# Attention stage: four small passes of VectorE given to ScalarE, and the first pair's keys computed ahead of the first distances

## The edit

Four passes of each group move from VectorE to ScalarE: the copy of the columns into the first layer norm, the normalisation of the rows of both layer norms, and the scaling by gamma and beta. ScalarE normalises as `rstd * x + nmr`, and VectorE makes the new 128x2 tile `nmr` (minus the mean, times `rstd`). VectorE's keys move up by one place: those of the first pair stand ahead of the first distances. The second shift now precedes the residual, and TensorE turns the second layer norm's rows back after the second pair's projections, not before. VectorE's step no longer normalises the second layer norm's rows at its end: ScalarE does it in the next step.

```diff
--- before.py
+++ after.py
@@ -1425,6 +1425,7 @@
         probT = sb("probT", [128, NHP, 128])
         vec = sb("vec", [128, NHP, M])
         y2 = sb("y2", [128, M])
+        nmr = [sb("nmr1", [128, NT]), sb("nmr2", [128, NT])]
 
         p_s = pb("p_s", (128, 2, 512))
         p_p = [pb("p_p0"), pb("p_p1")]
@@ -1439,6 +1440,7 @@
             sem("scores"), sem("r0"), sem("dist"), sem("min"), sem("low"), sem("shifted"), sem("exp"),
             sem("sum"), sem("inv"), sem("prob"))
         s_held = sem("pe_waits")
+        s_nmr = [sem("mean_rstd1"), sem("mean_rstd2")]
         s_pt, s_ptc, s_pv, s_vec, s_wo, s_res, s_y2, s_h = (
             sem("probT_made"), sem("probT"), sem("values"), sem("vec"), sem("out_product"), sem("x_kept"), sem("y2"),
             sem("h"))
@@ -1583,9 +1585,9 @@
                 pair(0)
                 if last:
                     apply(g - 1, 1 - s, 1)
+                pair(1)
                 if exists(g - 2):
                     ln2.to_columns(pe, g - 2)
-                pair(1)
                 if here:
                     scores(g, s, 1, lambda: pair(2))
                 else:
@@ -1640,6 +1642,24 @@
                     act.wait_ge(s_proj, 10 * g + 9 + t)
                     nc.scalar.copy(val[s][:, t, :], p_p[t][:, :]).then_inc(s_v, 1)
 
+            def copy_in(g):
+                act.wait_ge(ln1.s_t1, g)
+                nc.scalar.copy(by_position(ln1.hg[:, :]), columns(g)).then_inc(ln1.s_hg, 1)
+
+            def normalise(ln, which, g):
+                act.wait_ge(s_nmr[which], g + 1)
+                act.wait_ge(ln.s_t2, g)
+                for t in range(NT):
+                    last = nc.scalar.activation(ln.xn[:, t, :], ln.p_t[:, t * 128:(t + 1) * 128], ACT.Identity,
+                                                bias=nmr[which][:, t:t + 1], scale=ln.rstd[:, t:t + 1])
+                last.then_inc(ln.s_xn, 1)
+
+            def scale_y(g):
+                act.wait_ge(ln2.s_t2, g + 1)
+                if exists(g - 1):
+                    act.wait_ge(s_h, g)
+                nc.scalar.activation(y2[:, :], p_w[:, 0:M], ACT.Identity, bias=gb[:, 1:2], scale=gb[:, 0:1]).then_inc(s_y2, 1)
+
             def copy_x(g):
                 if exists(g - 1):
                     act.wait_ge(s_proj, 10 * g)
@@ -1685,11 +1705,17 @@
                 if last:
                     probs_out(g - 1, 1)
                 query(0)
+                if exists(g - 2):
+                    normalise(ln2, 1, g - 2)
                 if last:
                     vec_out(g - 1, 1)
                 if here:
                     exp(g, 0)
                 query(1)
+                if exists(g + 2):
+                    copy_in(g + 2)
+                if exists(g - 2):
+                    scale_y(g - 2)
                 query(2)
                 if here:
                     relu(g, 1)
@@ -1705,13 +1731,19 @@
                     vec_out(g, 0)
                 if ahead:
                     key_squares(g + 1, 1 - s, 1)
-
+                if exists(g + 2):
+                    normalise(ln1, 0, g + 2)
+
+            copy_in(0)
+            normalise(ln1, 0, 0)
+            copy_in(1)
             copy_x(0)
             for hp in range(NHP):
                 queries(0, 0, hp)
             for t in range(NT):
                 key_squares(0, 0, t)
             values_out(0, 0)
+            normalise(ln1, 0, 1)
             steps(act, body)
 
         @block.gpsimd
@@ -1795,59 +1827,61 @@
                 v.tensor_copy(x_res[s][:, :], ln1.xT[:, :]).then_inc(s_res, 1)
 
             def store_h(g):
-                dve.wait_ge(ln2.s_t2, g + 1)
-                v.tensor_scalar(y2[:, :], p_w[:, 0:M], gb[:, 0:1], gb[:, 1:2], ALU.mult, ALU.add).then_inc(s_y2, 1)
                 dve.wait_ge(s_y2, g + 1)
                 at = columns(g)
                 v.tensor_tensor(at, by_position(y2[:, :]), at, ALU.add).then_inc(s_h, 1)
 
+            def negative_mean(ln, which, g):
+                dve.wait_ge(ln.s_rstd, g + 1)
+                if exists(g - 1):
+                    dve.wait_ge(ln.s_xn, g)
+                v.scalar_tensor_tensor(nmr[which][:, :], ln.mv[:, :, 0], -1.0, ln.rstd[:, :], ALU.mult, ALU.mult)\
+                    .then_inc(s_nmr[which], 1)
+
             def body(g, s):
                 here, last, ahead = exists(g), exists(g - 1), exists(g + 1)
-                if exists(g + 2):
-                    ln1.copy_in(dve, g + 2, columns(g + 2), by_position)
                 def key(hp):
                     if ahead:
                         keys(g + 1, 1 - s, hp)
 
+                key(0)
+                if exists(g - 2):
+                    negative_mean(ln2, 1, g - 2)
                 if here:
                     distances(g, 0)
                     shift(g, 0)
-                key(0)
+                key(1)
                 if here:
                     probabilities(g, 0)
-                key(1)
+                key(2)
                 if exists(g - 2):
                     store_h(g - 2)
-                key(2)
                 if here:
                     distances(g, 1)
                 key(3)
+                if here:
+                    shift(g, 1)
                 if last:
                     residual(g - 1, 1 - s)
-                if here:
-                    shift(g, 1)
                 if exists(g + 2):
                     ln1.statistics(dve, g + 2)
                 if ahead:
                     keep(g + 1, 1 - s)
-                if exists(g + 2):
-                    ln1.normalise(dve, g + 2)
                 if here:
                     probabilities(g, 1)
+                if exists(g + 2):
+                    negative_mean(ln1, 0, g + 2)
                 if last:
                     ln2.statistics(dve, g - 1)
-                    ln2.normalise(dve, g - 1)
-
-            ln1.copy_in(dve, 0, columns(0), by_position)
+
             ln1.statistics(dve, 0)
-            ln1.normalise(dve, 0)
+            negative_mean(ln1, 0, 0)
             dve.wait_ge(s_const, CONST)
-            ln1.copy_in(dve, 1, columns(1), by_position)
             keep(0, 0)
             for hp in range(NHP):
                 keys(0, 0, hp)
             ln1.statistics(dve, 1)
-            ln1.normalise(dve, 1)
+            negative_mean(ln1, 0, 1)
             steps(dve, body)
     clear(nc, signals)
 
```

## What the kernel has to compute

```python
def _L1_attn_ref(h, Wq, Wkv, Wo, mu, gamma, beta):
    ...
    q = (h @ Wq).reshape(s, b, n, dh)
    k, v = jnp.split(h @ Wkv, 2, axis=-1)
    ...
    k0 = (k - mu[0]).transpose(2, 1, 0, 3)
    k1 = (k - mu[1]).transpose(2, 1, 0, 3)
    d0 = -scale / 2.0 * _sqdist(qt, k0)
    d1 = -1.5 * scale * _sqdist(qt, k1)
    score = jnp.maximum(d0, d1)
    score = score.transpose(2, 3, 1, 0)
    prob = jax.nn.softmax(score, axis=1)
    vec = jnp.einsum('ijbn,jbnd->ibnd', prob, v).reshape(s, b, n * dh)
    attn_out = vec @ Wo
    x = h + attn_out
    mean = jnp.mean(x, axis=-1, keepdims=True)
    var = jnp.mean(jnp.square(x - mean), axis=-1, keepdims=True)
    return (x - mean) / jnp.sqrt(var + LN_EPS) * gamma + beta
```

## Where the time went without the edit

| what | value |
|---|---|
| median of 3 runs | 2343.25 us (2341.45 to 2346.22) |
| the profiled execution, its own time | 2343.3 us |
| its span in the profile | 2341.5 us |
| mean granted TensorE clock | 0.93 |
| PE / DVE / ACT / POOL busy, share of span | 85% / 69% / 50% / 38% |
| first and last projection of the attention stage start at | 1438.0 and 1910.4 us |

### Profiler output for the unedited kernel

One profiled execution on the slowest core, in us unless ns is written; L12 is line 12 of the kernel. 1 busy time (PEld: TensorE's weight loads), 2 busy tenths in 40 slices (PEclk: granted clock), 3 DMA queues, 4 the chain that ended last, 5 costly groups with the idle time before them and its releaser, 6 DMA issues. The chain is left out here.

```text
span 2341.5 us, 46669 instructions
## 1 busy us (share of the span) xinstructions
PE 1994.6 (85%) x16679; PEld 1372.6 (59%) x16679; DVE 1609.0 (69%) x3576; ACT 1181.3 (50%) x1964; POOL 897.7 (38%) x748
## 2 busy tenths in 40 slices
PE   5899999879996899999999997988998884776760
PEld 4677888645553566666666664656666663554540
DVE  5526445457774888888888885777777775666663
ACT  2434334345552566667677674555555552652330
POOL 0000000024333577777787773000000002766772
PEclk9999999989997899999999998999999995778995
DMA  8851000069800100000000000000000003115544
GB/s 287 319 187 37 19 28 2 6 271 419 348 2 1 73 1 1 0 0 0 0 0 0 0 0 21 2 0 0 0 0 0 0 1 100 45 43 147 166 138 161
DMA packets 64714, 165.44 MB, mean 71 GB/s; under 512 B 12450, under 2 KB 43476, under 8 KB 55100
## 3 DMA queue, kind: packets, MB, share of 16 engines
q1 hardware_dynamic: 51580, 148.24, 17.8%
q0 software_dynamic: 7104, 12.71, 1.6%
q10 hardware_dynamic: 5888, 2.62, 0.4%
HBM read 68.62 MB, written 96.86 MB: 71 GB/s over the span
## 5 line engine op out<-in xcount | busy, mean ns | idle before, releaser
L1279 POOL TENSOR_TENSOR c_both<-c_hid 128x512 f32<-128x512 f32 x384 | 491.7, 1287 | 142.7 <-ACT c_hid L1252 105.1
L1252 ACT ACTIVATE c_hid<-c_scaled,c_b 128x1024 f32<-128x1024 f32 x384 | 437.0, 1150 | 171.1 <-DVE c_scaled L1326 156.1
L1326 DVE TENSOR_TENSOR c_scaled<-c_p_h,c_shares 128x1024 f32<-128x1024 f32 x384 | 454.8, 1217 | 79.1 <-PE c_p_h L1195 77.7
L1200 PE MATMUL c_p_o<-c_both,c_w 128*128 128x512 f32 x768 | 390.7, 591 | 0.0
L1193 PE MATMUL c_p_h<-c_x_hi,c_w_hi 128*128 128x512 f32 x384 | 290.8, 757 | 2.6 <-DVE c_w_lo L1349 2.6
L642 POOL TENSOR_TENSOR d_ln_rstd<-d_ln_var,d_ln_power 128x2 f32<-128x2 f32 x48 | 33.4, 696 | 478.2 <-DVE d_ln_var L638 478.2
L1200 PEld LDWEIGHTS c_p_o<-c_both,c_w 128*128 128x128 f32 x768 | 144.4, 188 | 35.5 <-issue 2.2
L1195 PE MATMUL c_p_h<-c_x_hi,c_w_lo 128*128 128x512 f32 x384 | 152.0, 396 | 0.0
L1194 PE MATMUL c_p_h<-c_x_lo,c_w_hi 128*128 128x512 f32 x384 | 151.8, 395 | 0.0
L247 POOL COPY a_work<-a_vec 128x64 f32<-128x64 f32 x4 | 1.2, 302 | 379.2 <-PE a_p_A L338 223.6
L2323 POOL DMA_INDIRECT e_again<-e_by,e_bid x126 | 127.0, 1008 | 50.6 <-issue 28.0
(11 more groups left out here) (323 smaller groups left out, 4500.5 us busy)
## 6 DMA issues: line engine op xcount, KB each, us to landing
slots<-b_blank SPq DMA_DIRECT2D x56, 1040.0 KB, 23.7
band_scratch<-a_work SPq DMA_DIRECT2D x16, 1024.0 KB, 5.5
a_work<-band_scratch SPq DMA_DIRECT2D x16, 1023.5 KB, 7.9
e_wb<-e_weights SPq DMA_DIRECT2D x63, 164.0 KB, 2.4
a_raw<-in_Wc SPq DMA_DIRECT2D x16, 512.0 KB, 4.5
e_xb<-slots SPq DMA_DIRECT2D x63, 130.0 KB, 2.2
e_yb<-e_again SPq DMA_DIRECT2D x12, 512.0 KB, 5.8
a_work<-in_x_tok SPq DMA_DIRECT2D x16, 256.0 KB, 3.1
```

The lines of the kernel that those rows point to most:

```text
L1200: nc.tensor.matmul(p_o[s][:, 0:N], w2[:, q, :], both[q % SLOTS][:, :], start=(q == 0), stop=(q == NQ - 1)).then_inc(s_down, 1)
L1252: nc.scalar.activation(hid[q % SLOTS][:, :, :], scaled[q % SLOTS][:, :, :], ACT.Gelu, bias=b1[:, q:q + 1]).then_inc(s_ge, 1)
L1279: nc.gpsimd.tensor_tensor(both[q % SLOTS][:, :], hid[q % SLOTS][:, 0, :], hid[q % SLOTS][:, 1, :], ALU.add).then_inc(s_bo, 1)
L1326: v.tensor_tensor(scaled[q % SLOTS][:, :, :], p_h[q % SLOTS][:, 0:N].unsqueeze(1).to_broadcast([128, 2, N]), shares[s][:, :, :], ALU.mult) ...
```

## Forecast, written ahead of the run

TensorE was taken to set the pace in the attention stage. 2.15 + 0.8 - 0.7, about 2.2 us per group, times some 22 groups gave 48 us, taken as 46: predicted 2297 us, range 2280 to 2322.

## On the chip

Change in run time: -2.5%.

The changed kernel takes 2287.8 us (median of 8 runs, 2284.7 to 2289.3) where the kernel before takes 2345.7 us beside it: ratio 0.9752, 95% interval 0.9741 to 0.9762, so 57.9 us or 2.5% less. The profiled execution took 2286.3 us, its span is 2284.3 us.

The account below looks back on a forecast made before the run.

Parts of the forecast that it names:

- The step that VectorE would end the first keys before TensorE needs them: VectorE's first key pass, ahead of the distances, starts about 1695.2 and ends about 1 us later, while TensorE still applies probabilities.
- The sum, 2.15 + 0.8 - 0.7 us per group: Attention stage: wait removed plus clock regained minus new waits on ScalarE, about 2.2 us per group.
- The first term, the wait: TensorE's idle time before the second pair's key product, 2.15 us per group, was to vanish.
- The second, the clock: TensorE's clock loss behind the stall, put at about 0.8 us per group, most of which was to vanish.
- the 0.7 us for new waits on ScalarE: New TensorE waits on ScalarE's normalisation and second query copy: 0.4 to 0.9 us per group allowed, 0.7 in the sum.
- the prediction's two times (1692.8 and 1692.2): ScalarE normalises the next rows only after the last key squares, near 1692.8; TensorE wants them about 1692.2.
- The exp in front of the second query copy: In ScalarE's queue exp now precedes the second query copy; expected as one source of new waits, no separate size.
- The two small terms of load: Per group, VectorE sheds about 2 us of 15.6 and ScalarE gets some 2 us on top of 11.1.
- The claim that VectorE doesn't become the limit: Attention stage: with about 2 us less of 15.6 per group, VectorE doesn't become the limit.

Follow-up runs that it names:

- three reductions: The changed kernel with three unused reductions over 128x512 (0.68 us each) on VectorE ahead of the first key pass: 2347.6 us, ratio 1.0004.
- with four: The changed kernel with four unused reductions over 128x512 (0.68 us each) on VectorE ahead of the first key pass: 2351.5 us, ratio 1.003.
- two unused reductions: The changed kernel with two unused reductions over 128x512 (0.68 us each) on VectorE ahead of the first key pass: 2312.3 us, ratio 0.9859.

## Looking back

### Why the prediction was right

The forecast was 2297 us, 46 less than before, with a range of 2280 to 2322; measured were 2287.8 us, 57.9 us less than the 2345.7 us of the kernel before. The direction and the mechanism held, the gain was put 12 us too low.

**The main cause.** In the attention stage TensorE waited 2.15 us in every group of positions until VectorE had read the first pair's keys out of PSUM, because the distances and the shift stood ahead of that pass, and in every second group it then ran at the lower clock. The change ends the wait: TensorE's idle time between 1480 and 1840 us fell from 36.7 to 4.7 us, and its granted clock rose from 0.96 to 1.00. With nothing but the new order of the keys the kernel took 2290.4 us, 55.8 of the 57.9 us. With unused work that made VectorE's first key pass end 2.7 us later, and nothing else moved in the changed kernel, it took 2351.5 us, the old time and a little more, though not by the same sum: the wait was 1.8 us and the clock low in one group of four.

**The step that VectorE would end the first keys before TensorE needs them** held: the pass ends at 1652.46 us and the product behind it starts at 1652.91 without a wait.

**The sum, 2.15 + 0.8 - 0.7 us per group.** A group took 20.50 us and takes 17.98, 2.52 us less. The first term, the wait, was right: 43.3 / 20 = 2.17 us per group, now 0.0. The second, the clock, follows from the timeline of the kernel before. In three groups in a row the second pair's key product waits equally long, 2.19, 2.15 and 2.18 us, but the eight matmuls that open the scores behind it take 1.09, then 1.99, then again 1.09 us. The first and the third of these key products:

```profile
1679.23 0.70 PE L1497 MATMUL d_p_p<-d_ln_xT,d_wk 128*128 128x256 f32 x2 [2.19 <-DVE d_kk L1750]
...
1720.20 0.70 PE L1497 MATMUL d_p_p<-d_ln_xT,d_wk 128*128 128x256 f32 x2 [2.18 <-DVE d_kk L1750]
```

The one between them, with the slow matmuls behind it, starts at 1699.01. So the slow group lasts 21.19 us and the one before it 19.78, a fall of the clock costs 1.41 us, and from 1480 to 1890 us every second group has one: 0.70 us per group. The 0.8 was read from a stretch of five groups that held three slow ones. The mis-sized term is the 0.7 us for new waits on ScalarE: 2.17 + 0.70 - 2.52 leaves 0.35 us. Of this TensorE's rows show 4.6 / 20 = 0.23 us as waiting, all of it before the first layer norm's rows are turned, where the prediction's two times (1692.8 and 1692.2) had made it about 0.6; what the other 0.12 us are isn't shown. The exp in front of the second query copy holds TensorE's matmuls for no time that the rows show. Besides, 23 groups are repeated, where 22 were counted, and the sum was rounded down twice, from 2.25 x 22 = 49.5 to 46 us. The two small terms of load were about right: VectorE shed 2.1 us per group for 2, ScalarE took on 2.4 for 2.

**The claim that VectorE doesn't become the limit** held more widely than argued: with the order alone VectorE was busy 85% of the stage and a group took 18.18 us against 17.98 of the full change. **The passes moved to ScalarE** were treated as part of one sum with the order. They are not added to it: alone, with the keys in the old order, they gave 39.0 us (with the change's two small moves, which that kernel keeps), because a normalisation, its wait for GpSimd's root and a copy no longer stood ahead of the distances; the wait fell from 2.15 to 0.85 us and the clock returned. After the order has taken the wait away, they and the two small moves in the order are worth 0.20 us per group; in the times that is 2 to 3 us, which the intervals of the two ratios don't separate.

The Trainium skill, page "Perfetto Trace Analysis", section "Optimizing Scalar/DVE Operations", advises moving work to ScalarE when VectorE is saturated, and shorter pieces where an unsaturated engine makes bubbles on others. This case has the condition of the second half, VectorE 76% busy (274.7 of 360 us) and TensorE waiting for it, but the larger gain came by neither remedy: it came from where one pass stood in VectorE's queue. And the moved passes, with VectorE far from saturated, were still worth 39.0 us while the old order stood.

**What stays open.** Why the clock falls after one wait and not after an equal one isn't settled: it fell in every second group of the kernel before and of the one with three reductions, and in every fourth with four. And TensorE's own small move, the turn of the second norm's rows behind the second pair's projections, and the second shift ahead of the residual weren't tried alone; beside the 55.8 us that come without them, they and the moved passes share 2 to 3 us.

### What to carry to other kernels

Where TensorE waits in every round on a bank that another engine must empty, look at what stands ahead of the emptying pass in that engine's queue, and put the pass first: here one reordering gave 55.8 us of 2346, more than four passes taken off the engine. Two remedies for one wait don't add, so measure each alone. Once the stage has no wait left, further delay on the chain costs nearly its full length, whatever the wait column shows: 1.36 us put back cost 1.26 us per group, while TensorE's key product waited only 0.6 us. And where the clock falls in some rounds only, count those rounds over a long stretch before pricing the loss: the stretch of five groups used here held three, the stage as a whole one in two.

### What the runs showed of the hardware

The clock is lost in steps, not in proportion to the wait. In the attention stage a repeated wait of TensorE of 0.6 us (two unused reductions) and of 0.85 us (passes moved, old order) left the granted clock at 1.00; 1.2 us (three reductions) brought it to 0.95 and 1.8 us (four) to 0.98; 2.15 us (the kernel before) to 0.96. In the same order, the clock was low in no group, in none, in every second, in every fourth and in every second. In the slow groups of the kernel with three reductions the same eight matmuls took 1.98 us where they took 1.09 us in the group before, after waits of 1.17 and 1.21 us, and one such fall cost 1.62 us; in the kernel before it cost 1.41 us, and with four reductions about 0.95 us (21.19 against 20.24). The clock in such a stretch is the lower of two levels, 1.2 and 2.4 GHz. The Trainium skill, page "TensorE: Matmul & The Clock Gate", section "What's actually happening", has the gate at half or full rate only; in the kernel before, from 1600 to 1740 us, single matmuls of this kind took 589 ns at the shortest and 1113 at the longest, a factor of 1.9, which agrees with that. So three reductions cost 35 us more than two, and the fourth only 4 us more: it adds 0.68 us per group, and the clock takes 0.24 us per group where it took 0.81.

The same work isn't equally long on both engines: the copy of 128x256 columns out of the wide `hT` takes 0.62 us on ScalarE, and a 128x128 normalising pass 0.46 us, where VectorE took 0.41 us for either. The Trainium skill, page "ScalarE: Activation LUTs", section "What ACT_TABLE_LOAD costs", gives 186 ns plus 0.833 ns per column and about 93 ns for each per-partition operand; with scale and bias so given, an estimate for 128 columns is 186 + 107 + 186 = 479 ns. The rows show 453 and 462 ns, so the trace agrees within 6%.
